# A software pipeline reordered: expansion first, Gram and shuffle one step later, another opening

**Trace summary.** The page is one execution under the profiler, slowest core; times in us unless marked ns, Lnnn a source line. Parts: engine busy times, 40 slices in busy tenths (PEclk is TensorE's granted clock), DMA queues, the critical chain, the costliest instruction groups (busy, mean ns, idle before and its releaser), DMA issues.

```text
span 194.9 us, 5295 instructions
## 1 busy us (share of the span) xinstructions
PE 152.3 (78%) x2211; PEld 103.6 (53%) x2211; DVE 114.9 (59%) x268; ACT 72.1 (37%) x185; POOL 103.1 (53%) x112
## 2 busy tenths in 40 slices
PE   0362396985849897989778999998999996959794
PEld 0261253334435564545466866665875665644593
DVE  0838124338789818675688765779868567460500
ACT  2007102244334282725245263364445534311111
POOL 5777777877777777777777777787000000000000
PEclk9999999999699999999999999999999999799969
DMA  5999553434346111111111111111000000000000
GB/s 164 379 210 219 103 123 94 111 110 123 95 130 185 34 29 30 27 27 24 30 30 28 27 28 27 30 32 27 10 3 0 3 3 0 3 2 3 0 0 0
DMA packets 6965, 12.21 MB, mean 63 GB/s; under 512 B 2445, under 2 KB 2701, under 8 KB 6718
## 3 DMA queue, kind: packets, MB, share of 16 engines
q1 hardware_dynamic: 3614, 8.47, 15.7%
q0 software_dynamic: 3328, 3.41, 9.0%
HBM read 11.87 MB, written 0.00 MB: 61 GB/s over the span
## 4 chain that ended last, share of the span: by engine, by line
PE 52%; DVE 18%; ACT 9%; issue 9%; DMA 6%; POOL 4%; SPq 0%; ACTq 0%; POOLq 0%; DVEq 0%
PE pg L400 7%; PE pv L385 6%; PE po L429 5%; PE pq L343 5%; DVE vary L837 5%; DMA emb<-table,idx 4%; PE pw L363 4%; PE pg L415 4%; DVE tt L847 4%; POOL emb L318 3%; PE ph L460 3%; ACT sq L642 3%; PE pv L377 2%; PE po L536 2%; PE ph L472 2%
## 5 line engine op out<-in xcount | busy, mean ns | idle before, releaser
L318 POOL DMA_INDIRECT emb<-table,idx x104 | 100.5, 966 | 31.8 <-issue 31.4
L837 DVE TENSOR_REDUCE vary<-sq 128x16 f32<-128x512 f32 x32 | 20.5, 681 | 19.0 <-ACT sq L642 18.9
L363 PEld LDWEIGHTS pw<-sel,emb 128*128 128x128 f32 x128 | 18.9, 190 | 14.8 <-issue 8.3
L363 PE MATMUL pw<-sel,emb 128*128 128x192 f32 (+4 forms) x128 | 21.9, 314 | 1.9 <-DVE emb L829 1.9
L642 ACT ACTIVATE sq<-pv 128x512 f32<-128x512 f32 x32 | 17.3, 593 | 12.9 <-PE pv L385 12.8
L343 PE MATMUL pq<-g,embt 128*128 128x128 f32 x104 | 16.4, 300 | 7.1 <-ACT embt L625 6.9
L847 DVE TENSOR_TENSOR tt<-pv,invy 128x512 f32<-128x512 f32 x32 | 20.6, 686 | 0.6
L343 PEld LDWEIGHTS pq<-g,embt 128*128 128x128 f32 x104 | 13.7, 202 | 13.2 <-ACT embt L625 11.0
L385 PE MATMUL pv<-wt,wvf 64*128 64x512 f32 x64 | 17.7, 633 | 0.0
L817 DVE TENSOR_TENSOR prod<-pq,emb 128x384 f32<-128x384 f32 (+1 forms) x16 | 9.4, 589 | 13.7 <-PE pq L343 10.5
L654 ACT ACTIVATE zq<-pg 128x144 f32<-128x144 f32 x16 | 4.6, 290 | 34.4 <-PE pg L400 34.4
(11 more groups left out here) (138 smaller groups left out, 211.3 us busy)
## 6 DMA issues: line engine op xcount, KB each, us to landing
wl<-wlt SPq DMA_DIRECT2D x8, 256.0 KB, 2.8
emb<-table,idx POOLq DMA_INDIRECT x104, 2.6
mw<-wlt SPq DMA_DIRECT2D x4, 256.0 KB
wb<-wlt SPq DMA_DIRECT2D x3, 256.0 KB, 8.6
w1s<-w SPq DMA_DIRECT2D x3, 256.0 KB, 2.7
b_sb<-pack_b SPq DMA_DIRECT2D x1, 648.5 KB, 5.0
dts<-denset SPq DMA_DIRECT2D x1, 512.0 KB, 5.4
w1s<-w SPq DMA_DIRECT2D x1, 512.0 KB, 7.5
```

The lines of the kernel that those rows point to most:

```text
L318: pool.indirect_dma_start(emb[:, k, :], None, table, bass.IndirectOffsetOnAxis(ap=idx[:, k:k + 1], axis=0)).then_inc(gathered[u], 16)
L363: mm = pe.matmul(pw[(t * UPT + mm_) % 2][:, (lo - UR * mm_) * PR:(hi - UR * mm_) * PR], lhs, sel[:, c, lo - b0:hi - b0, :].rearrange("p j ...
L837: dve.tensor_reduce(vary[u % 2][:, s * UR:(s + 1) * UR], sq[:, s, :].rearrange("p (b q) -> p b q", q=PR), AX.X, ALU.add).then_inc(vary_rea ...
```

**Timings so far.**

- time, median of 3 runs: 195.74 us (194.75 to 198.52)
- profiled execution: its own time / its span: 196.67 us / 194.9 us
- TensorE matmul busy: 152.3 us (78%)
- VectorE busy: 114.9 us (59%)
- ScalarE busy: 72.1 us (37%)
- GpSimd busy: 103.1 us (53%)
- chain that ended last, by engine: TensorE 52%, VectorE 18%, ScalarE 9%, issue 9%, DMA 6%, GpSimd 4%
- matmul busy from 20 to 40 us, 40 to 80, 80 to 140, 140 to 180: 15.25 of 20, 31.01 of 40, 53.39 of 60, 35.64 of 40
- first contraction / first expansion begins: 32.65 us / 42.01 us

**Reference program.**

```python
def layer_norm(x, g, b):                      # eps = 1e-5, over the last axis
    m = jnp.mean(x, axis=-1, keepdims=True)
    v = jnp.mean(jnp.square(x - m), axis=-1, keepdims=True)
    return (x - m) * jax.lax.rsqrt(v + EPS) * g + b
e = jnp.stack([tbl_f[ids[:, f]] for f in range(26)], axis=1)       # (512, 26, 64), 26 gathers
x = layer_norm(r_dense_t @ Wd.T, gd, bd)                            # (512, 128)
y = layer_norm(jnp.einsum('bnd,ed->bne', e, Ws), gs, bs)            # (512, 26, 128)
y = jnp.einsum('bne,pn->bep', y, Wsi)                               # (512, 128, 32)
y = jnp.swapaxes(layer_norm(y, gsi, bsi), 1, 2)
T = jnp.concatenate([x[:, None, :], y], axis=1)                     # (512, 33, 128)
Z = jnp.einsum('bnd,bmd->bnm', T, T)                                # Gram matrices, 33 x 33
z = layer_norm(Z[:, TRIL_I, TRIL_J] @ Wl.T, gl, bl)                 # flat layer, 528 -> 512
z = z * (jnp.arange(512) < 384)
h = jnp.concatenate([z, r_dense_t], axis=1)                         # (512, 768)
h = jnp.maximum(h @ W_top1 + b_top1, 0.0)                           # 512
h = jnp.maximum(h @ W_top2 + b_top2, 0.0)                           # 256
return h @ W_top3                                                   # (512, 1)
```

**Change tried.**

- On the DMA queue of SyncE, the small first loads are reordered (the offsets go to ScalarE's queue), the large loads of the flat layer's weights wait until unit 0 is gathered, and the eight loads of `wl` become two, one after the other.
- GpSimd's addition of the row numbers goes to VectorE; GpSimd writes the column of ones of `tt`, which ScalarE wrote before.
- `dense_rows(0)` and `(1)` stand before the loop and write the two halves of `pv`; `(2)`, `x_transposes` and `(3)` follow the quadratic form of unit 0. The first expansion waits for two of the four copies, the first Gram for all four.
- In each step TensorE does expansion, Gram of unit `i-1`, contraction, shuffle of unit `i-1`, transposes and quadratic form; ScalarE and VectorE follow this order.
- The flat layer's products 0 and 1 are at the end of one step, 2, 3 and 4 in the next. `x_sums` moves from step -1 to step 1 and `zx_weights` from steps 2 and 3 to 3 and 4, both into the bank `ph`.

The diff, cut to its core (lists of semaphore numbers and the bodies whose only change is the bank `ph` for `po` are left out):

```diff
@@ -233,7 +233,7 @@
 
         def d_bank(o):
 
-            return (pg[:, :], ph[:, :], pv[:, 0, :], pv[:, 1, :])[o]
+            return (pv[:, 0, :], pv[:, 1, :], pg[:, :], ph[:, :])[o]
 
         def z_out():
 
...
+            "table", "wsce", "xstd", "xn", "xt", "xs", "m0", "m1", "m2", "m3",
             "xrows", "wx0", "wx")
         @block.sync
         def _(sp):
             sp.dma_start(rel[:, :, :, :], lookups).then_inc(ld_rel, 16)
-            sp.dma_start(first[:, :, :, :], starts).then_inc(ld_first, 16)
             sp.dma_start(a_sb[:, :], pack_a).then_inc(ld_a, 16)
+            sp.dma_start(wds[:, :, :], wdt).then_inc(ld_x, 16)
+            sp.dma_start(dts[:, :, :], denset).then_inc(ld_dt, 16)
             sp.dma_start(b_sb[:, :], pack_b).then_inc(ld_b, 16)
             sp.dma_start(rest[:, 0:E], bsrep).then_inc(ld_bs, 16)
-            sp.dma_start(wds[:, :, :], wdt).then_inc(ld_x, 16)
-            sp.dma_start(dts[:, :, :], denset).then_inc(ld_dt, 16)
-
-
             sp.dma_start(w1s[:, KD:KW, :], w1[:, KD:KW, :]).then_inc(ld_wr, 16)
+
+
+            sp.wait_ge(gathered[0], 16 * kof(0)[1])
             for q in range(4):
                 n, lo = (NK, NK) if q < 3 else (NK - 1, NK + 1)
                 at = PR * ((q + 1) % 4)
@@ -282,11 +281,10 @@
                 at = PR * ((r + 1) % 4) + NM
                 sp.dma_start(wb[r:P:PR, 0:NK, :], wlt[at:at + NM, (r + 1) // 4, :].rearrange("(g q) d -> q g d", q=4)
                              ).then_inc(merged, 16)
-            for g in range(NG):
-                if g:
-                    sp.wait_ge(ld_wl, 16 * g)
-                sp.dma_start(wl[:, g, :], wlt[:, g, :]).then_inc(ld_wl, 16)
-            sp.wait_ge(ld_wl, 16 * NG)
+            for h in range(2):
+                sp.dma_start(wl[:, NG // 2 * h:NG // 2 * (h + 1), :], wlt[:, NG // 2 * h:NG // 2 * (h + 1), :]
+                             ).then_inc(ld_wl[h], 16)
+                sp.wait_ge(ld_wl[h], 16)
             for c in range(KD):
                 if c:
                     sp.wait_ge(ld_w1, 16 * c)
@@ -303,14 +301,10 @@
 
             pool.memset(zx[:, :], 0.0).then_inc(cleared, 1)
             pool.wait_ge(cleared, 1)
-            pool.memset(zx[96:97, :], 1.0).then_inc(cleared, 1)
+            pool.memset(mx[:, :, :], 0.0).then_inc(cleared, 1)
             pool.wait_ge(cleared, 2)
-            pool.memset(mx[:, :, :], 0.0).then_inc(cleared, 1)
+            pool.memset(tt[:, :, PR + 1], 1.0).then_inc(cleared, 1)
             pool.wait_ge(cleared, 3)
-            pool.wait_ge(ld_rel, 16)
-            pool.wait_ge(ld_first, 16)
-            pool.tensor_tensor(idx[:, :], rel[:, :, :, :].rearrange("p t c s -> p (t c s)"),
-                               first[:, :, :, :].rearrange("p t c s -> p (t c s)"), ALU.add).then_inc(idx_ready, 1)
             pool.wait_ge(idx_ready, 1)
             for u in range(NU):
                 k0, nk = kof(u)
@@ -318,6 +312,8 @@
                     pool.indirect_dma_start(emb[:, k, :], None, table,
                                             bass.IndirectOffsetOnAxis(ap=idx[:, k:k + 1], axis=0)
                                             ).then_inc(gathered[u], 16)
+                if u == 0:
+                    pool.memset(zx[96:97, :], 1.0).then_inc(cleared, 1)
 
 
         @block.tensor
@@ -369,7 +365,7 @@
 
                 if u == 0:
                     pe.wait_ge(setup_v, V["ws9r"])
-                    pe.wait_ge(dense_ready, KH)
+                    pe.wait_ge(dense_ready, 2)
                 else:
                     pe.wait_ge(t_ready, 2 * u)
                 for s in range(2):
@@ -390,9 +386,11 @@
                 pe.wait_ge(t_ready, 2 * u + 2)
                 if u == 0:
                     pe.wait_ge(setup_a, AS["xt"])
-                    pe.wait_ge(setup_a, AS["ones"])
+                    pe.wait_ge(cleared, 3)
+                    pe.wait_ge(dense_ready, KH)
                 if u:
-                    pe.wait_ge(zq_ready, u)
+                    pe.wait_ge(z_ready, u)
+                    pe.wait_ge(zx_ready, u)
                 for s in range(2):
                     for j in range(UR):
                         b = t * TILE + s * HALF + UR * m + j
@@ -423,12 +421,14 @@
                     if t:
                         pe.wait_ge(znt_ready, t)
                     else:
-                        pe.wait_ge(setup_a, AS["wx"])
                         pe.wait_ge(setup_v, V["mw"])
                 if g < NK:
                     pe.matmul(po[:, :], zs[t % 2][:, g, :], mw[:, g, :], start=(g == 0), stop=False)
                 else:
                     pe.wait_ge(zx_ready, UPT * (t + 1))
+                    if t == 0:
+                        pe.wait_ge(setup_a, AS["wx"])
+                        pe.wait_ge(cleared, 4)
                     pe.matmul(po[:, :], zx[:, t * TILE:(t + 1) * TILE], mw[:, g, :], start=False, stop=True
                               ).then_inc(o_done, 1)
 
...
@@ -543,62 +544,62 @@
             g_product()
             x_product()
             last_scale()
-            x_transposes()
+            dense_rows(0)
+            dense_rows(1)
             for i in range(-2, NU + 1):
                 t, k = i // UPT - 1, i % UPT
                 if 0 <= i < NU:
                     expand_bias(i)
                     expand(i)
+                if 0 <= i - 1 < NU:
+                    gram(i - 1)
                 if 0 <= i + 1 < NU:
                     contract(i + 1)
-                if 0 <= t and k == 0:
-                    flat_linear(t, 0)
                 if 0 <= t and k == 1:
-                    flat_linear(t, 3)
-                    flat_linear(t, 4)
+                    flat_linear(t, 2)
                 if 0 < t and k == 2:
                     top2(t - 1, 2)
                     top2(t - 1, 3)
                 if 0 <= t and k == 3:
                     top1(t, 0)
-                    top1(t, 1)
-                if i in (2, 3):
-                    zx_weights(2 * i - 4)
+                if i in (3, 4):
+                    zx_weights(2 * i - 6)
+                if 0 <= i - 1 < NU:
+                    shuffle(i - 1)
                 if 0 <= i + 2 < NU:
                     transposes(i + 2)
-                if 0 <= t and k == 0:
-                    flat_linear(t, 1)
-                if 0 < t and k == 1:
-                    top2(t - 1, 0)
+                if 0 <= t and k == 1:
+                    flat_linear(t, 3)
                 if 0 <= t and k == 2:
                     z_transposes(t)
                 if 0 <= t and k == 3:
-                    top1(t, 2)
-                if i == -1:
-                    x_sums()
+                    top1(t, 1)
                 if 0 <= i + 2 < NU:
                     quadratic(i + 2)
-                if 0 <= i < NU:
-                    gram(i)
-                if i in (-2, -1):
-                    dense_rows(2 * i + 4)
-                    dense_rows(2 * i + 5)
+                if i == -2:
+                    dense_rows(2)
+                    x_transposes()
+                    dense_rows(3)
                 if 0 <= t and k == 0:
-                    flat_linear(t, 2)
-                if 0 < t and k == 1:
+                    flat_linear(t, 0)
+                    flat_linear(t, 1)
+                if 0 < t and k == 0:
+                    top2(t - 1, 0)
                     top2(t - 1, 1)
+                if 0 <= t and k == 1:
+                    flat_linear(t, 4)
                 if 0 < t and k == 2:
                     top3(t - 1)
                 if 0 <= t and k == 3:
+                    top1(t, 2)
                     top1(t, 3)
-                if i in (2, 3):
-                    zx_weights(2 * i - 3)
-                if 0 <= i < NU:
-                    shuffle(i)
+                if i == 1:
+                    x_sums()
+                if i in (3, 4):
+                    zx_weights(2 * i - 5)
+            flat_linear(NT - 1, 2)
             flat_linear(NT - 1, 3)
             flat_linear(NT - 1, 4)
-            top2(NT - 2, 0)
-            top2(NT - 2, 1)
             top2(NT - 2, 2)
             top2(NT - 2, 3)
             top1_dense()
@@ -753,50 +750,51 @@
                 act.wait_ge(merged, 16 * N_MERGED)
                 act.activation(mw[:, g, :], mw[:, g, :], ACT.Copy, scale=gma[:, g:g + 1]).then_inc(setup_a, 1)
 
+            act.dma_start(first[:, :, :, :], starts).then_inc(ld_first, 16)
             load_table()
             wsce_copy()
             std_x()
-            x_norm()
-            ones()
-            x_affine()
+            dense_copy(0)
             for i in range(-2, NU + 1):
                 t, k = i // UPT - 1, i % UPT
+                if i == 2:
+                    x_sums_copy()
                 if 0 <= i < NU:
                     squares(i, 0)
                     squares(i, 1)
                 if 0 <= t and k == 2:
                     std_o(t)
+                if 0 <= i - 1 < NU:
+                    zq_base(i - 1)
```

(73 more changed lines are left out.)

**Outcome.** Faster: a run takes 3.8% less time than it did.

The changed kernel takes 188.51 us (median of 4 runs, 187.85 to 189.36), the kernel before 196.69 us on the same chip (4 runs, 194.75 to 198.52): ratio 0.9618, 95% interval 0.9515 to 0.9721. It is faster by 3.8%, where 7.3% was forecast (181.5 of 195.74 us). The executions of one kernel fall into a faster and a slower state and the ratios use the faster ones alone, so a ratio can differ a little from the quotient of the two medians.

A forecast was written before the change was run, and what follows sets the result against it. The prediction took TensorE to be bound by the first gather and dense branch in the opening, then nearly full. It summed 195.7 - 12 - 3 + 1 = 181.7 us and predicted 181.5 us, between 176 and 189.

The forecast's parts named there:

- Opening, 12 us: Before the first expansion: unit 0 gathered 5 us earlier, 7 us off the path after it; expansion starts near 30 us.
- 7 us for the reordering: From unit 0's transposes to first expansion (19.65 us): dense products, a copy wait and sums of x leave the path.
- Steady steps, 3 us: Expansion i+1 no longer waits for unit i's Gram, merge and shuffle; of 9.3 us, 3 counted as gain.
- Gathers as a floor: Gathers cost about 8.3 us a unit, last lands near 139 us; last transposes barely free, first steps held back a little.
- End, 1 us lost: At the end of the kernel: the last Gram opens a step of its own, costing 1 us.
- The strongest way to a slower result: At the first flat layer: held-back weights arrive late, TensorE stalls, about 201 us; chance of slower 0.03.

The follow-up runs named there:

- new opening alone: Kernel before with the change's loads and hold, row numbers, column of ones, dense rows and preparation order up to the first expansion, old loop: 189.16 us, ratio 0.9621.
- new loop alone: Kernel before with the change's step order and placement of flat layer, sums of x, zx_weights and mask preparation, opening as before: 193.18 us, ratio 0.9836.

**Why the prediction had the direction right and the size wrong.**

**The main cause of the measured gain is the opening.** With the new opening alone the kernel took 189.16 us, ratio 0.9621; with the whole change 188.51 us, ratio 0.9618. In the changed kernel the first expansion moved from 41.79 to 32.20 us.

**The step that failed: the prediction took the waits of Gram for the normalised rows (`tt`, 4.1 us before) and of the shuffle for the merged Gram matrices (`zq`, 5.2 us) as removable, from TensorE's rows, and did not walk VectorE's program in its new order.** VectorE's preparation of the flat layer's weights was a term at nothing. The wait for `tt` did go, but that for `zq` grew to 7.1 us. With the preparation moved into a gap of VectorE before the first expansion, and nothing else changed, that wait is 2.6 us and the kernel took 180.6 us (ratio 0.9252). By the medians, the ratios or the profiled spans the preparation had cost 6 to 8 us.

In the new order VectorE sums the squares of unit i, then merges the Gram matrices of unit i-1, and TensorE's shuffle of unit i-1, in mid-step, waits for this merge. 3.4 us of preparation at the end of step 0 and 3.0 us at the end of step 1 stand ahead of those sums. TensorE, whose program is in order, waited 2.86 and 1.83 us at the two shuffles and ran the next products at the lower clock. In the kernel before, the first block of this work did no harm: merge and shuffle of its own step had gone ahead of it, and it was done before the next squares were, for which VectorE still waited 0.97 us:

```profile
53.25 1.28 DVE L837 TENSOR_REDUCE vary<-sq 128x16 f32<-128x512 f32 x2 [0.97 <-ACT sq L642]
```

That 180.6 us is close to the forecast 181.5 is chance: the opening gave less than forecast, and the new loop with the preparation moved gave more (7.0 and 7.1 us by the spans, where 12 and 3 - 1 = 2 were forecast), as the stretches of the profiled executions show (us; u is the unit whose expansion starts or ends the stretch):

| | start to u0 | u0 to u1 | u1 to u5 | u5 to u15 | u15 to end | span |
|---|---|---|---|---|---|---|
| before | 41.8 | 8.5 | 37.6 | 79.2 | 27.9 | 194.9 |
| new opening alone | 34.0 | 9.6 | 37.1 | 79.1 | 28.1 | 187.9 |
| new loop alone | 40.9 | 5.3 | 42.0 | 76.8 | 26.2 | 191.3 |
| the change | 32.2 | 8.5 | 43.1 | 77.0 | 26.2 | 186.9 |
| the change, preparation moved | 32.6 | 7.9 | 37.3 | 76.9 | 26.2 | 180.8 |

**Opening, 12 us: mis-sized, it is worth 7.2** (189.16 us with the new opening alone, 196.32 before on that chip). The prediction put 5 us down to the hold on the large loads, because unit 0 would then be gathered by 17 us. It was (16.00), but the same loads then met the gathers of unit 1, for which TensorE waited 5.39 us. Without the hold the kernel took 187.47 us, no slower, though unit 0 came at 22.19 us as before. So the hold only moved the wait. With unit 0 at the same 22 us, the first expansion was still at 34.80 us, 7.0 us earlier than before. The likely reason is the order of the work, two dense products done while the gather was awaited and the rest placed where TensorE would have stood for unit 0's normalisation; the parts were not tried one by one. The prediction's 7 us for the reordering holds up to the first expansion, but about 2 of them are the product for the sums of x (2.08 us), which TensorE does all the same, in step 1 instead of step -1. Where that product stayed ahead, in the kernel with the opening alone, the first expansion came at 33.97 us.

**Steady steps, 3 us: nearly right.** From the sixth to the sixteenth expansion every kernel with the new loop takes 2.2 to 2.4 us less than before, and the loop alone took 193.18 us against 196.32, 3.1 us. On top of the new opening it brought nothing measurable (0.9618 against 0.9621), because the first steps took back what the steady ones gave: from the second to the sixth expansion the opening alone needs 37.1 us, the change 43.1.

**Gathers as a floor: not reached.** The last of the sixteenth unit's gathers was issued by 138.3 us and its transposes began at 142.6, as forecast; the gathers that did hold TensorE back were those of units 1 and 2, through the large loads, for 6.8 us in sum, where the prediction had "a little".

**End, 1 us lost: wrong way, by the profiles.** From the sixteenth expansion to the end it is 26.2 us in the change and in the new loop alone, 27.9 before and 28.1 with the new opening alone. The clock has a part in it: in both kernels with the old loop the last `w1s` products ran slower than in the change. What lowered it there, and how much of the difference is the order of the work, was not separated.

**The strongest way to a slower result** (weights late for the first flat layer) didn't happen. Even with the loads held back until unit 2 was gathered, the kernel took 186.04 us.

What stays open: why the kernel with the new opening and only Gram and shuffle put back lost the whole gain (195.3 us against 195.84). The flat layer's placement, kept from the new loop, is the suspect: the kernel was slow in the steady steps, where that placement differs from the old one (83.7 us from the sixth to the sixteenth expansion, 79.1 with the old loop whole). But it was argued and not tried by itself. The 10.5 and 11.0 us of the fourth and fifth steps in every kernel with the new loop, which hold the `zx_weights` products, were not taken apart. And the preparation was not moved in the kernel with the new opening and the old loop, so it is open how much of the 180.6 us needs the new loop.

**What to carry to other kernels.**

When a reordering puts a short operation of a second engine behind a longer one, walk that engine's whole program in the new order, one-time work in the first steps included: work that was hidden behind a later wait can come to stand in front of the one that paces the loop. Put one-time work where its engine is idle before the loop begins. A load that is held back until the first transfer has landed can collide with the second, as here; count the gain at the second unit, not at the first. And work that is moved from ahead of a milestone to behind it makes the milestone earlier, not the end.

**What the runs showed of the hardware.**

The same gather landed in a median of 2.5 us and, next to the large weight loads, in up to 8.7 us, and one issue of it took 2.48 us instead of 0.95. Of the gathers issued from 14 to 22 us the median landing was 2.4 us with the loads held back until unit 2 was gathered, 6.2 us with the hold of the change and 8.5 us without a hold. With the longest hold TensorE's longest wait for a gather was 2.4 us instead of 5.4. The Trainium skill, page "DMA: Bandwidth & Descriptors", section "Issuing engines are not separate DMA queues", says that transfers started from the scalar, sync and gpsimd engines run on the same 16 DMA engines and interleave; these landings, gathers from GpSimd's queue beside loads from SyncE's, agree.

TensorE's low clock followed its waits. It stood 5.39 us for unit 1, until 29.13 us, and from 28 to 36 us the granted clock was 0.50, the lower of its two levels, 1.2 instead of 2.4 GHz; the four expansion matmuls took 1.92 us there, against 1.02 at 53.98 us. Around and behind the wait of 2.86 us (until 48.00 us) it fell again, from 1.00 (44 to 46 us) to 0.50 (48 to 52 us); with VectorE's preparation out of the way it was 1.00 from 46 us on. So waits cost more than their own length: 4.4 us of them came with 1.4 us of slower work. The granted clock doesn't show every such stretch: in the kernel before, behind the wait of 4.36 us, four dense products took 3.19 us (25.81 us) and the next four 1.88, while the profile gives 1.00 throughout. The Trainium skill, page "TensorE: Matmul & The Clock Gate", Part 1, says that the array is at 1.2 GHz by default and activity releases it to 2.4 GHz; the traces agree with the two levels and with the order, idle first and slow matmuls after.
